# Semaphores cleared in the next stage, the first quad's stack loaded by the projections, the last quad's inverses moved

**Trace summary.** The page is one execution under the profiler, slowest core; times in us unless marked ns, Lnnn a source line. Parts: engine busy times, 40 slices in busy tenths (PEclk is TensorE's granted clock), DMA queues, the critical chain, the costliest instruction groups (busy, mean ns, idle before and its releaser), DMA issues. The chain is left out here.

```text
span 3026.8 us, 49395 instructions
## 1 busy us (share of the span) xinstructions
PE 2513.4 (83%) x15190; PEld 1630.5 (54%) x15190; DVE 1970.1 (65%) x5524; ACT 1450.4 (48%) x3366; POOL 1126.2 (37%) x1584
## 2 busy tenths in 40 slices
PE   6883997688699999968858993789569999995998
PEld 5662996354333333447737993667452333334776
DVE  5652886556488888656646884555448887873544
ACT  3331554223258878724324552333454787873443
POOL 4655444555422232317663445552131221230000
PEclk9996998788789999979878996999787999997999
DMA  3433555445534554343444554321354444434010
GB/s 112 145 131 100 180 180 175 132 146 169 130 72 82 114 118 94 77 145 136 143 119 144 179 174 134 101 87 49 122 144 90 85 107 98 100 92 147 23 34 28
DMA packets 248879, 350.77 MB, mean 116 GB/s; under 512 B 42881, under 2 KB 197042, under 8 KB 242482
## 3 DMA queue, kind: packets, MB, share of 16 engines
q1 hardware_dynamic: 208690, 238.52, 29.9%
q0 software_dynamic: 39936, 109.11, 10.6%
HBM read 196.80 MB, written 149.92 MB: 115 GB/s over the span
## 5 line engine op out<-in xcount | busy, mean ns | idle before, releaser
L1246 DVE CUSTOM_DVE_ANT_0 attn_heads_masked_s<-attn_heads_s_ps,attn_heads_causal 128x768 bf16<-128x768 f32 (+7 forms) x1024 | 726.6, 754 | 166.2 <-PE attn_heads_s_ps L1048 165.0
L1165 ACT ACTIVATE attn_heads_probs<-attn_heads_st_ps 128x512 f32<-128x512 f32 (+3 forms) x1536 | 663.5, 494 | 243.6 <-PE attn_heads_st_ps L1067 229.0
L1048 PE MATMUL attn_heads_s_ps<-attn_heads_k_st,attn_heads_q_st 96*128 96x512 bf16 (+3 forms) x1536 | 404.5, 344 | 60.6 <-DMA attn_heads_k_st<-k_dram 45.2
L1067 PE MATMUL attn_heads_st_ps<-attn_heads_q_st,attn_heads_k_st 99*128 99x512 bf16 (+3 forms) x1536 | 422.3, 332 | 1.0 <-ACT attn_heads_probs L1165 0.7
L1083 PE MATMUL attn_heads_o_ps<-attn_heads_probs,attn_v_sb 128*32 128x512 f32 (+3 forms) x3072 | 331.4, 504 | 0.2
L1067 PEld LDWEIGHTS attn_heads_st_ps<-attn_heads_q_st,attn_heads_k_st 99*128 99x128 bf16 x1536 | 134.8, 97 | 336.5 <-ACT attn_heads_probs L1165 244.8
L1544 POOL DMA_INDIRECT xs_dram<-moe_route_xn,rows_at x256 | 265.0, 1035 | 122.4 <-issue 73.2
L991 POOL TENSOR_SCALAR_AFFINE_SELECT attn_heads_probs<-attn_heads_probs 128x512 f32<-128x512 f32 x256 | 164.4, 642 | 369.9 <-ACT attn_heads_probs L1165 368.1
L2039 POOL DMA_DIRECT2D ys_dram<-moe_expert_y_sb x288 | 157.8, 548 | 245.6 <-DVE moe_expert_y_sb L2157 245.4
L1048 PEld LDWEIGHTS attn_heads_s_ps<-attn_heads_k_st,attn_heads_q_st 96*128 96x128 bf16 x1536 | 135.9, 100 | 182.3 <-DVE attn_heads_row_max L1246 76.3
L2113 ACT ACTIVATE moe_expert_xT_hi<-moe_expert_xT_ps 128x256 fp32r<-128x256 f32 x288 | 110.8, 385 | 170.7 <-PE moe_expert_xT_ps L2057 170.0
(11 more groups left out here) (272 smaller groups left out, 5969.9 us busy)
## 6 DMA issues: line engine op xcount, KB each, us to landing
moe_expert_x_sb<-xs_dram SPq DMA_DIRECT2D x288, 128.0 KB
ys_dram<-moe_expert_y_sb POOLq DMA_DIRECT2D x288, 128.0 KB, 2.1
o_dram<-attn_heads_oT SPq DMA_DIRECT2D x64, 256.0 KB, 5.7
moe_route_w_raw<-in_L_ffn_we_dram SPq DMA_DIRECT2D x96, 128.0 KB
q_dram<-attn_proj_parts SPq DMA_DIRECT2D x32, 384.0 KB, 2.8
k_dram<-attn_proj_parts SPq DMA_DIRECT2D x32, 384.0 KB, 2.6
attn_heads_q_st<-q_dram SPq DMA_DIRECT2D x32, 384.0 KB, 6.0
attn_heads_k_st<-k_dram SPq DMA_DIRECT2D x32, 384.0 KB, 7.6
```

The lines of the kernel that those rows point to most:

```text
L1048: last = pe.matmul(s_ps[:, at + a // TILE, 0:w], q_st[0:DEPTH, r, h, i * P:(i + 1) * P], k_st[0:DEPTH, r, h, a:a + w], start=True, stop=True)
L1067: pe.matmul(st_ps[:, v % NB, 0:w], k_st[0:ROWS, n % R, h, j * P:(j + 1) * P], q_st[0:ROWS, n % R, h, first:first + w], start=True, stop=Tr ...
L1165: act.activation(probs[:, G % NR, h, 0:w], st_ps[:, v % NB, 0:w], ACT.Exp, scale=scale)\
L1246: dve.tensor_tensor_reduce(out=masked_s[:, use % 4, 0:w], in0=s_banks[:, at * TILE:at * TILE + w], in1=causal[:, SEQ - w:SEQ], scale=1.0, ...
```

**Starting point.**

| | before |
|---|---|
| median of three runs | 3035.8 us |
| profiled execution, its own time | 3028.54 us |
| profiled execution, span of the core | 3026.8 us |
| TensorE busy | 2513.4 us (83%), 15190 matmuls |
| VectorE busy | 1970.1 us (65%) |
| ScalarE busy | 1450.4 us (48%) |
| GpSimd busy | 1126.2 us (37%) |
| mean granted TensorE clock | 0.901 of full speed |

**Task.**

```python
x = x + 0.5 * moe(layernorm(x))            # 16 experts, top 4, and a shared expert
x = x + attn0(layernorm(x))                # 16 heads of 16, causal, with biases
x = x + 0.5 * moe(layernorm(x))            # the same experts
x = x + 0.5 * lut_ffn(layernorm(x))        # weights w = lut[idx], 256 -> 688 -> 256
x = x + attn1(layernorm(x))                # causal, no biases
x = x + 0.5 * lut_ffn(layernorm(x))
```

**Patch.** A small class holds a stage's semaphores. They stay allocated over the next stage, whose SyncE clears them behind its first loads, and the block that cleared them is gone at nine of ten boundaries. The stack of quad 0 is a buffer of its own (stack0), taken before the project stage; SyncE loads it there, ahead of the stores of tile 7 in the first attention and of tile 4 in the second. In the first attention the gathered expert rows (y_sb) lie in the same buffer until then. The memset of the -1 rows becomes three memsets. In the heads stage the loads of the last two tiles' rows (their first half, kd 0) are issued before the store and the maxima of that turn, and VectorE inverts their sums after it has rounded and split tile 0.

```diff
+class PhaseSemaphores:
+    def clear(self, sp):
+        for s in self.sems:
+            sp.sem_clear(s)
+    def give_way(self, later):
+        self.held.close()
+        self.held, self.sems = later.held, later.sems
...
-def project_phase(nc, name, x_in, w_qkv, b_qkv, q_dram, k_dram, v_sb, consts, combine=None, lookup=None):
+def project_phase(nc, name, before, x_in, w_qkv, b_qkv, q_dram, k_dram, v_sb, stack0, first_loaded, consts, combine=None, lookup=None):
+    FIRST_STACK = TILES - 1 if combine else 4
...
-            y_sb = sb("y_sb", [P, RY, TOP_K, D])
+            y_sb = stack0[:, :, :, :].rearrange("p a h t -> p (a h t)").bitcast(F32).rearrange("p (r k d) -> p r k d", r=RY, k=TOP_K)
...
+                before.clear(sp)
                 for t in range(TILES):
                     if combine:
                         x_complete(sp, t)
                         sp.dma_start(x_out_v[t, :, :, :], x_sb[:, t % RX, :, :]).then_inc(x_stored[t % RX], 16)
                     if lookup:
                         store_found(t)
+                    if t == FIRST_STACK:
+                        for r in range(2):
+                            sp.wait_ge(qk_stored[r], 64 * (t // 2))
+                        load_stack(sp, 0, q_dram, k_dram, stack0[:, 0, :, :], stack0[:, 1, :, :], first_loaded)
                     for m in range(4):
...
-        with nc.Block() as block:
-            @block.sync
-            def _(sp):
-                for s in sems:
-                    sp.sem_clear(s)
+        before.give_way(used)
...
+def load_stack(sp, n, q_dram, k_dram, q_to, k_to, loaded):
+    b, quad = divmod(n, QUADS)
+    q_v, k_v = (x[b, quad // 2, :, :, :].rearrange("l (d q h) t -> (l d) q (h t)", d=HD, h=QUAD)[:, quad % 2, :] for x in (q_dram, k_dram))
+    for at, ql, kl, count in STACK:
+        to = slice(at * HD, (at + count) * HD)
+        sp.dma_start(q_to[to, :, :], q_v[ql * HD:(ql + count) * HD, :]).then_inc(loaded, 16)
+        sp.dma_start(k_to[to, :, :], k_v[kl * HD:(kl + count) * HD, :]).then_inc(loaded, 16)
...
                     if n > 0:
                         store(n - 1, 1)
+                    if n == NQ - 2:
+                        load_rows(EARLY, 0)
+                        load_rows(EARLY + 1, 0)
                     if n == NQ - 1:
                         for t in (EARLY, EARLY + 1):
                             put_inverses(sp, t, 0)
...
-                    if n == NQ - 2:
-                        load_rows(EARLY, 0)
-                        load_rows(EARLY + 1, 0)
-
-                load(0)
                 load(1)
...
                     if n == 0:
                         for t in range(RX):
                             load_x(t)
+                        before.clear(sp)
                     output_ahead(n)
...
-                pool.memset(k_st[DEPTH:ROWS, :, :, :], -1.0).then_inc(ones_ready, 1)
-                pool.wait_ge(ones_ready, 1)
+                for r in range(R):
+                    pool.memset(k_st(r)[DEPTH:ROWS, :, :], -1.0).then_inc(ones_ready, 1)
+                pool.wait_ge(ones_ready, R)
...
                 copy_turn(NQ - 1)
-                invert(EARLY, 0)
-                invert(EARLY + 1, 0)
                 for t in range(ROUNDED):
                     for kd in range(KD):
                         round_rows(t, kd)
                     for kd in range(KD):
                         split(t, kd)
+                    if t == 0:
+                        invert(EARLY, 0)
+                        invert(EARLY + 1, 0)
```

More of the change, by code:

```diff
@@ L23, with __init__, new, take @@
 EPS = 1e-5
+class PhaseSemaphores:
+    def __init__(self, nc):
+        self.nc = nc
+        self.held = ExitStack()
+        self.sems = []
+    def new(self, name):
+        self.sems.append(self.held.enter_context(self.nc.semaphore(name)))
+        return self.sems[-1]
+    def clear(self, sp):
+        for s in self.sems:
+            sp.sem_clear(s)
+    def take(self, other):
+        self.sems += other.sems
+        self.held.push(other.held.pop_all())
+    def give_way(self, later):
+        self.held.close()
+        self.held, self.sems = later.held, later.sems
 def wait_alone(engine, sem, value, passed):
@@ L101, in ps @@
             return ctx.enter_context(nc.psum_tensor(f"{name}_{n}", shape, dt))
-        sems = []
+        used = PhaseSemaphores(nc)
         def sem(n):
-            sems.append(ctx.enter_context(nc.semaphore(f"{name}_{n}")))
-            return sems[-1]
+            return used.new(f"{name}_{n}")
         w_raw = sb("w_raw", [P, 3, KD, D])
@@ L698, with heads_phase @@
 SPREAD_AFTER = 24
-def heads_phase(nc, name, q_dram, k_dram, v_sb, o_dram, inv_dram, x_in, x_out, w_o, b_o, consts):
+STACK = [(0, 0, 0, 3), (3, 0, 1, 2), (5, 0, 2, 1)]
+def load_stack(sp, n, q_dram, k_dram, q_to, k_to, loaded):
[5 more added lines that the diff above has]
+        sp.dma_start(k_to[to, :, :], k_v[kl * HD:(kl + count) * HD, :]).then_inc(loaded, 16)
+def heads_phase(nc, name, before, q_dram, k_dram, v_sb, stack0, first_loaded, o_dram, inv_dram, x_in, x_out, w_o, b_o, consts):
     ident, identb = consts["ident"], consts["identb"]
@@ L714, in heads_phase @@
     ROWS = DEPTH + SPLIT
-    STACK = [(0, 0, 0, 3), (3, 0, 1, 2), (5, 0, 2, 1)]
     LOAD = 2 * len(STACK) * 16
@@ L748, in ps @@
             return ctx.enter_context(nc.psum_tensor(f"{name}_{n}", shape, dt))
-        sems = []
+        used = PhaseSemaphores(nc)
         def sem(n):
[L753 to L757, removed]
+            return used.new(f"{name}_{n}")
+        more_st = sb("more_st", [P, R - 1, 2, QUAD, SEQ], BF16)
         row_max = sb("row_max", [P, 2, UNITS])
@@ L783, in heads_phase @@
         o_ps = ps("o_ps", [P, OB, TILE])
-        stack_loaded = [sem(f"stack_loaded{r}") for r in range(R)]
+        stack_loaded = [first_loaded] + [sem(f"stack_loaded{r}") for r in range(1, R)]
         neg_loaded = [sem(f"neg_loaded{r}") for r in range(2)]
@@ L823, in heads_phase, with q_st, k_st @@
         y_free = sem("y_free")
+        def q_st(r):
+            return stack0[:, 0, :, :] if r == 0 else more_st[:, r - 1, 0, :, :]
+        def k_st(r):
+            return stack0[:, 1, :, :] if r == 0 else more_st[:, r - 1, 1, :, :]
         x_in_v = x_in.rearrange("(t s p) d -> t p s d", p=P, s=SUB)
@@ L872, in load @@
                 def load(n):
[L873 to L879, removed]
+                    load_stack(sp, n, q_dram, k_dram, q_st(n % R), k_st(n % R), stack_loaded[n % R])
                 def store(n, half):
@@ L887, in put_max @@
                     sp.wait_ge(s_free, turn_over(m))
-                    sp.dma_start(q_st[DEPTH:ROWS, m % R, :, :].rearrange("l h t -> l (h t)"),
+                    sp.dma_start(q_st(m % R)[DEPTH:ROWS, :, :].rearrange("l h t -> l (h t)"),
                                  turned[0:SPLIT * UNITS, m % 2, :]).then_inc(neg_loaded[m % 2], 16)
@@ L1047, in unit @@
                         w = min(TILE, (i + 1) * P - a)
-                        last = pe.matmul(s_ps[:, at + a // TILE, 0:w], q_st[0:DEPTH, r, h, i * P:(i + 1) * P],
-                                         k_st[0:DEPTH, r, h, a:a + w], start=True, stop=True)
+                        last = pe.matmul(s_ps[:, at + a // TILE, 0:w], q_st(r)[0:DEPTH, h, i * P:(i + 1) * P],
+                                         k_st(r)[0:DEPTH, h, a:a + w], start=True, stop=True)
                     last.then_inc(s_full, 1)
@@ L1066, in scores_t @@
                         pe.wait_ge(exp_done, v - NB + 1)
-                    pe.matmul(st_ps[:, v % NB, 0:w], k_st[0:ROWS, n % R, h, j * P:(j + 1) * P],
-                              q_st[0:ROWS, n % R, h, first:first + w], start=True, stop=True).then_inc(st_full, 1)
+                    pe.matmul(st_ps[:, v % NB, 0:w], k_st(n % R)[0:ROWS, h, j * P:(j + 1) * P],
+                              q_st(n % R)[0:ROWS, h, first:first + w], start=True, stop=True).then_inc(st_full, 1)
                 def times_v(G):
@@ L1110, in _ @@
                     unit(g)
-                pe.wait_ge(ones_ready, 1)
+                pe.wait_ge(ones_ready, R)
                 for n in range(NQ):
@@ L1317, in make_constants, with route_phase @@
     return {"ident": ident, "identb": identb, "eps": eps, "neg_half": neg_half}
-def route_phase(nc, name, x_in, x_mid, xs_dram, slot_dram, w_router, experts, shared, w_hi, w_lo, rows_at, cw_at, tiles, consts, soft):
+def route_phase(nc, name, before, x_in, x_mid, xs_dram, slot_dram, w_router, experts, shared, w_hi, w_lo, rows_at, cw_at, tiles, consts, soft):
     ident, eps, neg_half = consts["ident"], consts["eps"], consts["neg_half"]
@@ L1944, in _, with expert_phase @@
                     add_y(TILES - 1, half)
[L1946 to L1953, removed]
+        before.give_way(used)
+def expert_phase(nc, name, before, xs_dram, ys_dram, slot_dram, w_hi, w_lo, rows_at, tiles, consts, soft):
     ident = consts["ident"]
@@ L2167, in _, with moe_phase @@
                         copy_y(i - 3)
```

(36 more changed lines are left out.)

**Forecast.** Stage boundaries were taken to bound themselves, engines idling until SyncE passed barriers and clears. Gains of 21 + 13 + 4 = 38 us were to take 3035.8 to about 2998 us, range 2980 to 3018.

**Outcome.** Faster: a run takes 1.5% less time than it did.

| | before | after |
|---|---|---|
| median of four runs each | 3030.26 us | 2976.52 us (2972.27 to 3003.77) |
| ratio, 95% interval | | 0.9849 (0.9804 to 0.9894) |
| span of the profiled execution | 3026.8 us | 2974.0 us |
| mean granted TensorE clock | 0.901 | 0.903 |

A forecast was written before the change was run, and what follows sets the result against it.

The forecast's parts named there:

- the clearing block: Nine stage boundaries: removed barrier and clears estimated at 1.5 us each, 13 us in all.
- the three parts: First quad's stack load 21 us, clearing block at nine boundaries 13 us, last quad's loads and inverses 4 us.
- The load's wait: Start of each attention stage: of 12.05 us from load issue to first score some 10.5 go, twice: 21 us.
- that slower outcome: Early load holds projections back by the 21 us saved, nine sets of clears delay loads 2 us each: 3041 us.
- The clears in the next stage: Clears return in SyncE's stream behind the next stage's first loads, where SyncE has slack.
- The inverses: Last quad of each attention: VectorE gains about 6 us, some 2 us per attention on the path, 4 in all.

**Why the prediction was right, and which of its terms were off.**

The forecast was 2998 us from 3035.8, a gain of 38 us; the median came to 2976.5 us against 3030.3, a difference of 54 us, while the ratio 0.9849 times 3035.8 is 2990 us, a gain of 46 us (32 to 60 by the interval). The direction was right, and so was the mechanism of the part that was forecast as the largest, the load that the first quad waits for. The price of the clearing block was put at half of what it was, and it turned out to be the larger part. Read from the traces, the three parts come to 54.8 us and not 38. That the time by the ratio still falls into 2980 to 3018 us owes something to the width of that range; the median as measured lies 3.5 us below it.

**Main cause of the gain.** The time came out of the pauses at the stage boundaries: about half of it from the removed clearing blocks, nearly all of which is semaphore clears that SyncE no longer issues while every engine waits, and most of the rest from the load that the first quad waited for. In the traces of before and after the first is 25.6 us (22.9 of it clears), the second 23.0, and the stretches with the moved inverses are 6.2 us shorter: 54.8 us beside the 52.8 between the spans. Each of the two large parts was made alone on the chip: the early load gave 0.9895 (0.9868 to 0.9923) of the time before, the moved clears 0.9890 (0.9858 to 0.9923).

**The load's wait.** Forecast: of 12 us from first transfer to first score, the causal mask leaves 1.5, so 10.5 us twice. Measured, from first transfer to VectorE's first maximum: 12.84 to 1.43 us and 13.03 to 1.43 us, 11.4 and 11.6. The mechanism held to the name of the releaser, GpSimd's mask. Only the end point was taken one step early: the pause that counts ends where VectorE starts, not where TensorE does, which is about 1 us later in the kernel before.

**No loss in the projections.** The strongest way to be slower was that the early load holds up the stage that issues it. The second project stage, from TensorE's first matmul to its last, took 101.5 to 103.3 us in three kernels with the early load and 102.0 to 104.3 in three without it. The first scattered too much to tell, 254 to 273 us with the load and 266 to 267 without, but the kernel with the early load alone was faster as a whole. The sum for that slower outcome, 3041 us, left out the 4 us of the inverses; with them it is 3037.

**The clearing block: the step that failed.** Forecast: the removed barrier and its clears are worth an estimated 1.5 us at each of nine boundaries, 13 us. Measured: 0.6 to 4.7 us, 25.6 in all. The mistake was to price a boundary and not what stood in it; no row gave the 1.5 us. With the barrier put back and the clears left in the next stage the nine pauses grew by only 2.7 us; the other 22.9 are the clears themselves, 0.060 us each. They run one behind the other on SyncE with all engines at the barrier, so the price goes by the number of semaphores: 4.7 us behind a heads stage with 70, 2.9 and 2.2 behind the project stages with 46 and 27, 0.6 and 1.2 behind an expert stage with 17. The two heads boundaries were in the trace before the change, with 7.69 us from the last store's issue to the next transfer where the boundary behind the first lut stage, with 37 semaphores, had 5.38; reading one boundary of the least kind, 6.4 us behind an expert stage, hid that.

The Trainium skill, in "Runtime: NRT & Kernel Launch", section "The ~15µs preamble/postamble breakdown", states about 355 ns for the signal round over five engines in the barrier that the runtime puts ahead of a kernel. The runs here agree in size for a barrier inside a kernel: the kept one made eight of nine pauses 0.31 to 0.55 us longer, one clear included.

**The clears in the next stage.** Forecast: SyncE has slack for them. From the first transfer of a stage to TensorE's first matmul the stages other than heads changed by less than 1 us in the kernel after (10.59 to 10.52 us in the second route stage, 15.61 to 16.13 in the second project stage), so they cost nothing that shows there.

**The inverses.** Forecast: VectorE gains about 6 us, of which TensorE's wait of 1.66 us is on the path, some 2 us per attention. Measured: the wait itself went to zero. What that gave is less sure. From the last maximum to the last matmul the stretches were 3.7 and 2.5 us shorter after than before. Over all the traces the two heads stages took 58.5 to 61.5 us with the inverses in front (three kernels, six stretches, mean 60.0) and 56.6 to 58.6 with them moved (likewise, mean 57.9). The means differ by 2.1 us per attention, the size that was forecast, but the ranges meet: with the early load alone, the inverses in front, both stretches took 58.5 us.

A part of the difference goes with the clock. In the first 15 us behind the last maximum the granted clock was 0.94 and 0.93 of full speed in the kernel before and 0.90 and 0.91 with the clears alone moved, but 1.00 with the early load alone and in all six stretches with the inverses moved. Of the first heads stage, ScalarE copied out the last quad's first half 28.4 us behind the last maximum in the kernel before, 26.7 with the early load alone, and 25.0 with the inverses moved. Up to that copy the move is worth 1.7 us at the same clock, and what goes with the clock is as much again; by the last matmul the means of 58.5 and 57.9 leave 0.6 us. How much of the move reaches the end of the stage is therefore not settled. Whether the wait brings the lower clock is open, since both clocks occur with it. These rows show the clock, the stretch behind the last maximum of the first heads stage in the kernel before:

```profile
1251.20:1266.20 15.00, 12.97 (x99) 5.42 (x102) 7.33 (x12) 10.47 (x29) 9.20 (x13) 0.94 0.20 60
```

with the early load alone, where TensorE waited 1.47 us for the rounded rows:

```profile
1241.30:1256.30 15.00, 13.16 (x105) 5.04 (x105) 7.55 (x11) 10.55 (x29) 9.01 (x13) 1.00 0.20 60
```

and in the kernel after, where it did not wait (columns: stretch, its length, busy time of TensorE, its weight loads, VectorE, ScalarE and GpSimd, granted clock, share of the DMA engines, GB/s):

```profile
1231.10:1246.10 15.00, 14.62 (x119) 6.53 (x119) 5.60 (x14) 11.21 (x32) 8.14 (x14) 1.00 0.07 22
```

**What stays open.** The times of the two parts made alone, 33 and 30 us by their medians, add up to more than the 54 us of the whole change. Their intervals reach down to 23 us each, about what the traces count (23.0 and 25.4), so nothing contradicts; but the runs don't settle the last few us. In the trace of the early load alone the span is 30.4 us shorter than before, of which 5.5 us stand in the last quads, where nothing was changed but the clock was higher. The kernels with the inverses alone and with the barrier kept were timed once each, and only their traces are used here.

**What to carry to other kernels.**

Housekeeping between two barriers is serial time for the whole core: count the instructions in it, not the barriers, and move them to where their engine has slack. At each stage's start look for the transfer that the first instruction waits for and ask how early its source is complete; here it was complete tiles before, and the early load cost its stage nothing that shows. A stretch that got shorter is no proof of a change in it until the same stretch has been looked at without the change: the inverses' stretch was as short once where they had not been moved. When a part is worth a few tenths of a per cent, read it from the pause that it shortens, since whole stages vary by more from run to run.

**What the runs showed of the hardware.**

- A semaphore clear on SyncE took about 0.06 us (22.9 us for 379), and an extra barrier over all engines, with one clear in it, made eight of nine pauses 0.31 to 0.55 us longer.
- The same instructions of one project stage took 254 to 273 us in two executions, at a granted clock of 0.88 and 0.84: a scatter of 19 us, a third of the whole gain here.
